# The opening of the first attention: another order of the loads, and x turned in two halves

## The edit

The key and value weights are loaded as four blocks of 128 rows of the contraction, each with a semaphore of its own, and TensorE waits for each block at its first use. The first context block goes ahead of the key weight, the value weight goes ahead of x, x comes in two halves of four sequences, and each block of the query weight is followed by its own part of the bias. The norm weights are loaded behind the value bias. The statistics of x are taken by half. TensorE turns the first four sequences ahead of the query units, and each of the other four ahead of query units 1 to 4; a query unit waits only for the copies of the sequences that it reads.

```diff
+    LATER = {1: 4, 2: 5, 3: 6, 4: 7}
...
-        made = [(n, 0, c) for n, c in UNITS] + [("x", b) for b in range(B)] + q_units
+        made = [(n, 0, c) for n, c in UNITS] + [("x", b) for b in range(BY_HALF)]
+        for i, u in enumerate(q_units):
+            made += ([("x", LATER[i])] if i in LATER else []) + [u]
...
-                sp.dma_start(wk[:], Wk).then_inc(wk_in, 16)
-                for c in range(3):
-                    context(0, c)
+                def queries_weight(n):
+                    sp.dma_start(wq[:, :, n * D:(n + 1) * D], Wq[:, :, n * D:(n + 1) * D]).then_inc(wq_in[n], 16)
+                    sp.dma_start(bqb[:, n * D:(n + 1) * D], rows(bq[n * D:(n + 1) * D])).then_inc(bq_in[n], 16)
+
+                def half_of_x(h):
+                    lo, hi = h * BY_HALF, (h + 1) * BY_HALF
+                    sp.dma_start(k.res[:, lo:hi], x[lo:hi].rearrange("b s d -> s b d")).then_inc(x_in[h], 16)
+
+                context(0, 0)
+                for kc in range(KC):
+                    sp.dma_start(wk[:, kc, :], Wk[:, kc, :]).then_inc(wk_in[kc], 16)
+                context(0, 1)
                 sp.dma_start(bkb[:], rows(bk)).then_inc(bk_in, 16)
-                sp.dma_start(k.res[:, 0:B], x.rearrange("b s d -> s b d")).then_inc(x_in, 16)
+                context(0, 2)
+                for kc in range(KC):
+                    sp.dma_start(wv[:, kc, :], Wv[:, kc, :]).then_inc(wv_in[kc], 16)
+                sp.dma_start(bvb[:], rows(bv)).then_inc(bv_in, 16)
                 sp.dma_start(qnT[:], qn.rearrange("(p a) -> p a", a=1)).then_inc(qk_in, 16)
                 sp.dma_start(knT[:], kn.rearrange("(p a) -> p a", a=1)).then_inc(qk_in, 16)
-                sp.dma_start(wv[:], Wv).then_inc(wv_in, 16)
-                sp.dma_start(bvb[:], rows(bv)).then_inc(bv_in, 16)
-                sp.dma_start(wq[:, :, 0:D], Wq[:, :, 0:D]).then_inc(wq_in[0], 16)
-                sp.dma_start(bqb, rows(bq)).then_inc(bq_in, 16)
+                half_of_x(0)
+                queries_weight(0)
+                half_of_x(1)
                 for n in range(1, 4):
-                    sp.dma_start(wq[:, :, n * D:(n + 1) * D], Wq[:, :, n * D:(n + 1) * D]).then_inc(wq_in[n], 16)
+                    queries_weight(n)
...
+                def turn_x(b):
+                    pe.wait_ge(xn_made, b + 1)
+                    pe.wait_ge(*R.free("x", b))
+                    for kc in range(KC):
+                        mm = nc.tensor.transpose(R.bank("x", b)[:, kc * S:(kc + 1) * S], xn[b % 2][:, kc * P:(kc + 1) * P],
+                                                 k.ident[0:S, 0:S])
+                    mm.then_inc(R.fills("x", b), 1)
...
-                pe.wait_ge(wk_in, 16)
                 for u in range(6):
-                    if u == 2:
-                        pe.wait_ge(wv_in, 16)
                     for kc in range(KC):
+                        if u == 0:
+                            pe.wait_ge(wk_in[kc], 16)
+                        if u == 2:
+                            pe.wait_ge(wv_in[kc], 16)
                         project(0, u, kc)
                 pe.wait_ge(ident_made, 1)
-                for b in range(B):
-                    pe.wait_ge(xn_made, b + 1)
-                    pe.wait_ge(*R.free("x", b))
-                    for kc in range(KC):
-                        mm = nc.tensor.transpose(R.bank("x", b)[:, kc * S:(kc + 1) * S], xn[b % 2][:, kc * P:(kc + 1) * P],
-                                                 k.ident[0:S, 0:S])
-                    mm.then_inc(R.fills("x", b), 1)
                 turn_rows(chain[0])
-                for b in range(B):
-                    pe.wait_ge(*R.empty("x", b))
+                for b in range(BY_HALF):
+                    turn_x(b)
                 for i, u in enumerate(q_units):
                     if u[1] != "rest" and u[2] == 0:
                         pe.wait_ge(wq_in[u[1]], 16)
+                    if i in LATER:
+                        turn_x(LATER[i])
+                    if u in q_units[0:FULL]:
+                        for b in range(u[2] * P // S, min(((u[2] + 1) * P - 1) // S + 1, B)):
+                            pe.wait_ge(*R.empty("x", b))
                     queries(u)
                     turn_rows(chain[i + 1])
...
+                def measure(half):
+                    lo, hi = half * BY_HALF, (half + 1) * BY_HALF
+                    dve.wait_ge(x_in[half], 16)
+                    for b in range(lo, hi):
+                        dve.bn_stats(stats[:, b, :], k.res[:, b, :]).then_inc(gathered, 1)
+                    for b in range(lo, hi):
+                        dve.wait_ge(gathered, lo + b + 1)
+                        dve.bn_aggr(stat[:, b, :], stats[:, b, :]).then_inc(gathered, 1)
+                    dve.wait_ge(gathered, 2 * hi)
+                    dve.tensor_scalar(var[:, lo:hi], stat[:, lo:hi, 1], LN_EPS, None, ALU.add).then_inc(var_ready, 1)
+
+                def normalize(b):
+                    if b >= 2:
+                        dve.wait_ge(*R.full("x", b - 2))
+                    dve.wait_ge(rstd_made, b // BY_HALF + 1)
+                    dve.tensor_scalar(xn[b % 2], k.res[:, b, :], stat[:, b:b + 1, 0], rstd[:, b:b + 1],
+                                      ALU.subtract, ALU.mult).then_inc(xn_made, 1)
...
                 take(("k", 0, 0))
                 take(("k", 0, 1))
-                dve.wait_ge(rstd_made, 1)
                 dve.wait_ge(bv_in, 16)
...
+                take_values(0, 0)
+                sum_squares(("k", 0, 0))
+                take(("k", 0, 2))
+                scale(("k", 0, 0))
                 sum_squares(("k", 0, 1))
-                scale(("k", 0, 0))
+                measure(0)
+                take_values(0, 1)
+                normalize(0)
+                normalize(1)
+                take_values(0, 2)
+                normalize(2)
+                normalize(3)
+                scale(("k", 0, 1))
                 sum_squares(("k", 0, 2))
-                scale(("k", 0, 1))
-                dve.wait_ge(bq_in, 5 * 16)
+                measure(1)
+                normalize(4)
+                normalize(5)
                 for i, u in enumerate(q_units):
+                    if u[1] == "rest":
+                        dve.wait_ge(bq_in[4], 4 * 16)
+                    elif u[2] == 0:
+                        dve.wait_ge(bq_in[u[1]], 16)
                     take(u)
                     scale(chain[2 + i])
                     sum_squares(u)
+                    if i in (0, 1):
+                        normalize(6 + i)
...
-                pool.wait_ge(var_ready, 1)
-                pool.tensor_tensor(rstd[:], var[:], k.half[0:S, :].to_broadcast([S, B]), ALU.pow).then_inc(rstd_made, 1)
-                for u in chain[0:3 + len(q_units)]:
+                for w, u in enumerate(chain[0:3 + len(q_units)]):
                     squares(u)
                     root(u)
+                    if w in (1, 2):
+                        half = w - 1
+                        lo, hi = half * BY_HALF, (half + 1) * BY_HALF
+                        pool.wait_ge(var_ready, half + 1)
+                        pool.tensor_tensor(rstd[:, lo:hi], var[:, lo:hi], k.half[0:S, :].to_broadcast([S, BY_HALF]), ALU.pow) \
+                            .then_inc(rstd_made, 1)
...
-                for b in range(B):
-                    act.wait_ge(*R.full("x", b))
-                    act.copy(xnT[:, :, b * S:(b + 1) * S], R.bank("x", b)[:, 0:KC * S].rearrange("p (c s) -> p c s", c=KC)) \
-                        .then_inc(R.empties("x", b), 1)
                 act.wait_ge(const, 2)
-                for u in chain[0:len(q_units) + 1]:
+                copy_rows(chain[0])
+                for b in range(BY_HALF):
+                    copy_x(b)
+                for i, u in enumerate(chain[1:len(q_units) + 1]):
+                    if i in LATER:
+                        copy_x(LATER[i])
                     copy_rows(u)
```

More of the change, by code:

```diff
@@ L233, in stage_L0_attention @@
         ident_cleared, ident_made, banks_cleared = sem("ident_cleared"), sem("ident_made"), sem("banks_cleared")
-        x_in, wk_in, wv_in, wq_in, wo_in = sem("x_in"), sem("wk_in"), sem("wv_in"), [sem(f"wq_in{n}") for n in range(4)], sem("wo_in")
+        x_in, wk_in, wv_in = [[sem(f"{n}_in{i}") for i in range(c)] for n, c in (("x", 2), ("wk", KC), ("wv", KC))]
+        wq_in, wo_in = [sem(f"wq_in{n}") for n in range(4)], sem("wo_in")
         c_in = [sem(f"ctx_in{c}") for c in range(3)]
-        bk_in, bv_in, bq_in, mask_in, qk_in = sem("bk_in"), sem("bv_in"), sem("bq_in"), sem("mask_in"), sem("qk_norm_in")
+        bk_in, bv_in, mask_in, qk_in = sem("bk_in"), sem("bv_in"), sem("mask_in"), sem("qk_norm_in")
+        bq_in = [sem(f"bq_in{n}") for n in range(5)]
         const, gathered, var_ready, rstd_made = sem("constants"), sem("bn"), sem("var"), sem("rstd")
@@ L285, in context @@
```

(46 more changed lines are left out.)

## The computation

```python
xn = layernorm(x)                                  # eps 1e-5, no weights
q = xn @ Wq + bq                                   # 800 x 2048
k = ctx @ Wk + bk                                  # 361 x 512 for each sequence
v = ctx @ Wv + bv
q = q * rsqrt(mean(q * q over head) + 1e-6) * qn   # by head of 128
k = k * rsqrt(mean(k * k over head) + 1e-6) * kn
x = x + softmax(q @ k.T * 128 ** -0.5 + mask) @ v @ Wo
```

## Baseline

| what | value |
|---|---|
| time, median of 3 runs | 2628.95 us (2627.56 to 2630.33) |
| the profiled execution's own time | 2627.51 us |
| its span | 2625.8 us |
| TensorE busy (matmul) | 2439.7 us, 93% |
| VectorE busy | 1404.7 us, 53% |
| ScalarE busy | 796.0 us, 30% |
| GpSimd busy | 807.8 us, 31% |
| mean granted clock of TensorE | 0.954 |

### One profiled run, no edit

One profiled execution on the slowest core, in us unless ns is written; L12 is line 12 of the kernel. 1 busy time (PEld: TensorE's weight loads), 2 busy tenths in 40 slices (PEclk: granted clock), 3 DMA queues, 4 the chain that ended last, 5 costly groups with the idle time before them and its releaser, 6 DMA issues. The chain is left out here.

```text
span 2625.8 us, 31302 instructions
## 1 busy us (share of the span) xinstructions
PE 2439.7 (93%) x10614; PEld 1311.0 (50%) x10634; DVE 1404.7 (53%) x3514; ACT 796.0 (30%) x2081; POOL 807.8 (31%) x779
## 2 busy tenths in 40 slices
PE   7999999989999999999789898699997999997998
PEld 3455555555455555555545555444443444443444
DVE  4544343125112326776557676766653555558886
ACT  1134444212011125555420100411111556543332
POOL 2665454104000023310223233300000566653333
PEclk8999999989999999999679898799999999997999
DMA  6025200033465522100332123600003121101000
GB/s 183 1 76 202 89 16 8 1 102 117 165 224 201 203 82 63 53 28 3 123 114 96 72 96 120 232 15 9 4 9 105 44 56 53 44 26 36 9 9 10
DMA packets 92371, 203.29 MB, mean 77 GB/s; under 512 B 18426, under 2 KB 37274, under 8 KB 90174
## 3 DMA queue, kind: packets, MB, share of 16 engines
q1 hardware_dynamic: 86078, 188.26, 21.4%
q0 software_dynamic: 6144, 13.13, 1.8%
HBM read 150.45 MB, written 45.94 MB: 75 GB/s over the span
## 5 line engine op out<-in xcount | busy, mean ns | idle before, releaser
L3457 POOL TENSOR_SCALAR a_p<-a_p,a_li 100x257 f32<-100x257 f32 x252 | 188.3, 767 | 117.2 <-DVE a_li L3315 117.2
L633 POOL TENSOR_SCALAR a_shared<-a_shared,a_li 128x361 f32<-128x361 f32 x104 | 131.5, 1265 | 182.4 <-DVE a_li L538 182.4
L2496 PE MATMUL bank<-f_xT,s_w 128*128 128x400 f32 x512 | 182.2, 511 | 1.3 <-ACT f_xT L2520 1.3
L3061 PE MATMUL bank<-l_early,a_ctx 128*128 128x512 f32 (+1 forms) x384 | 179.1, 612 | 0.0
L2122 PE MATMUL bank<-s_wgu,f_xT 128*128 128x512 f32 x384 | 168.9, 593 | 0.7 <-ACTq L2304 0.7
L2496 PEld LDWEIGHTS bank<-f_xT,s_w 128*128 128x128 f32 x512 | 99.6, 195 | 78.7 <-issue 6.8
L1843 POOL DMA_INDIRECT a_got<-slots_y,slots_of x32 | 34.0, 1062 | 318.7 <-POOLq L1183 309.9
L2122 PEld LDWEIGHTS bank<-s_wgu,f_xT 128*128 128x128 f32 x384 | 72.7, 190 | 92.2 <-issue 90.5
L3061 PEld LDWEIGHTS bank<-l_early,a_ctx 128*128 128x128 f32 (+1 forms) x384 | 68.5, 188 | 84.4 <-issue 84.4
L335 PE MATMUL bank<-a_wk,a_ctx 128*128 128x512 f32 (+1 forms) x192 | 94.9, 615 | 10.5 <-DMA a_ctx<-in_ctxT 10.5
L335 PE MATMUL bank<-a_wv,a_ctx 128*128 128x512 f32 (+1 forms) x192 | 93.4, 607 | 9.9 <-DMA a_wv<-in_L_xattn_Wv 9.9
(11 more groups left out here) (449 smaller groups left out, 5087.7 us busy)
## 6 DMA issues: line engine op xcount, KB each, us to landing
slots_x<-zero SPq DMA_DIRECT2D x4, 4096.0 KB, 26.9
f_triple<-in_L_ffn_triples SPq DMA_DIRECT2D x16, 768.0 KB, 4.2
rounded<-f_triple SPq DMA_DIRECT2D x16, 768.0 KB, 3.3
s_whole<-in_L_ffn_w SPq DMA_DIRECT2D x24, 512.0 KB, 3.8
e_wg<-in_L_ffn_w_gate SPq DMA_DIRECT2D x16, 704.0 KB, 4.7
e_wu<-in_L_ffn_w_up SPq DMA_DIRECT2D x16, 704.0 KB, 6.2
e_wd<-in_L_ffn_w_down SPq DMA_DIRECT2D x16, 512.0 KB, 4.2
e_xg<-slots_x SPq DMA_DIRECT2D x16, 512.0 KB, 5.3
```

The lines of the kernel that those rows point to most:

```text
L633: pool.tensor_scalar(p[s % NP], p[s % NP], li[:, b % 2, h:h + 1], None, ALU.mult).then_inc(normed, 1)
L2496: mm = nc.tensor.matmul(banks[f % 2][:, 0:GT], w[:, kc, f * P:(f + 1) * P], xT[:, kc, :], start=(kc == 0), stop=(kc == KC - 1))
L3061: mm = nc.tensor.matmul(bank[0:m, :], columns[:, kc], w[:, kc, :], start=(kc == 0), stop=(kc == KC - 1))
L3457: pool.tensor_scalar(p[g % 2][j][:, lo:hi], p[g % 2][j][:, lo:hi], li[:, h, i:i + 1], None, ALU.mult) \
```

## On the chip

Faster: a run takes 0.5% less time than it did.

| | time, median | ratio to before | first query unit | first score product | span of the profiled execution |
|---|---|---|---|---|---|
| before | 2629.57 us (5 runs) | | 48.55 us | 147.01 us | 2625.8 us |
| after | 2617.32 us (5 runs) | 0.995, 95% interval 0.9937 to 0.9964 | 31.55 us | 131.22 us | 2611.1 us |

A forecast was written before the change was run, and what follows sets the result against it. TensorE, waiting for data, was taken to bound the opening. Savings of 1.5, 8, 2.6 and 2 us make 14.1; given back 1.8 and about 2.3; net 10.0 us, so 2618.9 us, range 2612.5 to 2623.5.

The forecast's parts named there:

- TensorE sets the pace in the opening, and a shift of it is a shift of the end: Opening: TensorE stands still for lack of data; behind the first query unit's start at 48.55 us it hardly waits.
- The first product starts at about 5.5 us, saving 1.5: TensorE's first product: from 7.05 us to about 5.5 us, where the memsets of the banks end, saving 1.5 us.
- The wait for the value weight shrinks from 9.9 to about 2 us: Ahead of the first value unit: value weight lands near 16 us, at 200 GB/s for about 3.0 MB, saving 8 us.
- The slow restart goes, saving 2.6: First value unit: 6.26 us where full clock takes about 3.5; the excess mostly goes, saving 2.6 us.
- Four turns of x ahead of the queries instead of eight save 2: Ahead of the query units: four instead of eight turns of x, a stretch of 6.4 us before, save 2 us.
- Given back among the query units, 4.1 us: Query units: four moved turns cost 1.8 us, and the first one's wait for the second half's statistics about 2.3.
- the forecast 1.8: Query units: the four moved turns cost TensorE about 0.45 us each, 1.8 us.
- The 2.3: First moved turn: waits about 2.3 us, for half of 4.84 us of statistics and a 1.66 us root on GpSimd.
- The way to the other side: Opening: moved turns each stall about 3.9 us, value weight near 25 us; 15.6 us lost, about 2634 us; slower 0.04.

The follow-up runs named there:

- a second set of runs: The whole change once more, unaltered, against the kernel before: 2615.07 us (6 runs) against 2629.49 us (11 runs), ratio 0.9947.

## Review

### Why the prediction was right, and which of its terms were off

The main cause of the measured 12.25 us (14.4 us in a second set of runs) is that TensorE's 9.89 us wait for the value weight is gone with no other wait of that length put in its place. It is 9.9 of the 17.0 us by which the first query unit starts earlier. It took both halves of the change. With the old loads under the new order of the work the kernel took 2626.76 us, 1.3 us less than the kernel before; with the new loads under the old order of the work it took 2636.09 us, 8.0 us more. In the first the wait for the value weight was still there, 9.94 us. In the second it was gone, and TensorE waited 17.76 us for a PSUM bank, since VectorE measured all of x, which then landed at 30.7 us, before it took the first key unit out. No run moved VectorE's work on the keys ahead and left all else as it was; that this part of the new order ends the 17.76 us rests on that trace.

1. *TensorE sets the pace in the opening, and a shift of it is a shift of the end.* Right for the first attention. The first score product (queries by keys, behind the last query unit) came 15.8 us earlier in one trace and 14.0 in a second, and at the end of the first attention both were 15.7 us ahead. Whether all of it reaches the end is open: the spans were 14.7 and 18.4 us shorter, and the medians of the times 12.25 and 14.4 us.

2. *The first product starts at about 5.5 us, saving 1.5.* It started at 5.39, saving 1.7. With each weight in one transfer it started at 6.99 us.

3. *The wait for the value weight shrinks from 9.9 to about 2 us.* Mis-sized: it went to 0. The last of its four blocks had landed by 13.8 us, and the forecast had it land near 16, at 200 GB/s for all 3.0 MB. That rate stood in slices in which x was moving; in the new order the slices from 6 to 13.5 us moved 291 to 340 GB/s. This term was off by 2 us.

4. *The slow restart goes, saving 2.6.* The first value unit took 3.60 instead of 6.26 us, 2.7 saved. The granted clock was 0.73 over 16 to 26 us and 0.59 over 26 to 32 us while and after TensorE waited, and 1.00 in both stretches after the change. The Trainium skill, "TensorE: Matmul & The Clock Gate", section "What's actually happening", has the idle array at 1.2 GHz and the busy one at 2.4; the trace agrees, with 0.85 us from one matmul record to the next where the granted clock was 0.50 (25 to 30 us) and 0.43 where it was 1.00.

5. *Four turns of x ahead of the queries instead of eight save 2.* 2.7 us: that stretch took 6.42 us before and 3.69 after (27.86 to 31.55 us). Together items 2 to 5 make the 17.0 us by which the first query unit came earlier (31.55 instead of 48.55 us), where 14.1 were forecast.

6. *Given back among the query units, 4.1 us.* This is the term most off: 2.9 us too much was taken off. It was 1.2 us (98.5 us from the first query unit to the first score product before, 99.7 after). The four moved turns cost 1.5 us, 0.37 each (a unit with a turn took 4.24 us where one without takes 3.87), close to the forecast 1.8. The wait for the second half's statistics was 0.88 us and not 2.3, since most of it passed behind the first query unit. (The 2.3 was not worked out from its rows: half the statistics and the root are 4.1 us.) And one gain was missing from the sum: before, that unit ran partly at the lower clock (0.79 over 48 to 56 us) and the next began 5.29 us later instead of 3.87, and these 1.4 us went too. The three come to about 0.9 of the 1.2 us. With all eight sequences turned ahead of the query units TensorE waited 4.95 us for the second half, and the kernel took 2621.94 us; hiding that wait is worth about 5.7 us of the opening.

The mechanism was right, and the net forecast of 10.0 us was short: the opening gained 15.8 us in one trace and 14.0 in the other, and both stood at 15.7 at the end of the first attention. That the time of 2617.32 us lay only 1.6 us from the forecast 2618.9 is in part luck, as the median gained less than the opening did, by scatter or by a loss further on. With 15.7 us it would have been about 2613.3, still inside the range, by 0.8 us.

The way to the other side, in which the second half of x stalls every moved turn and smaller packets hold the value weight near 25 us, did not occur: only the first moved turn waited, 0.88 us, and the value weight had landed by 13.8 us. The slack for x was small, though: VectorE started on the second half at 31.80 us, and with the same loads x landed at 30.7 in the trace of the kernel with the old order of the work.

### What to carry to other kernels

When a transfer is moved ahead because an engine waits for it, look at what it pushes back and at every engine that waits for that in program order: here x landed 7 us later, and without the new order of the work, VectorE's above all, the kernel lost 8 us instead of gaining 12 to 14. Size a wait from the rows of the transfers that will stand in the queue, not from those that stand there now. A wait for statistics costs little when half the data is enough to start and the other half's wait passes behind a long unit of products: 0.88 us here, where it was 4.95 us with nothing to hide it.

### What the runs showed of the hardware

An opening of one kernel differs by 1.5 us from one execution to the next. In the two traces of the whole change the sixteen matmul records of the first two key units took 8.89 and 10.38 us. The first of them came slowly: TensorE's weight loads, one for each record, were 0.85 us apart until 12.03 us in the second trace, and 0.43 us apart from 8.97 us on in the first. That is the spacing of the lower clock, though the granted clock of the profile reads 1.00 there in both. The landing of the key weight's blocks makes at most 0.1 us of the difference: the last load that waited for a block started 2.9 us behind the first load in one trace and 3.0 in the other. The same section of the Trainium skill's "TensorE: Matmul & The Clock Gate" tells that the count of slow matmuls at the start of one kernel varies from run to run; these two traces agree.

The pace behind a wait in the middle of the kernel varies too: after 3.4 us without work the same four records took 3.48 us in one execution, at a granted clock of 0.57, and 1.98 us in another, at 1.00.

The queue from SyncE moved 291 to 340 GB/s while the weights were in flight in rows of 2 KB, and 203 to 238 in the four slices from 13.5 us on, when the queue had come to x, which goes in rows of 2 KB too, but to 100 partitions and not 128. So the size of the rows alone did not set the rate. What else in the mix did wasn't tried.
